# A fused token pipeline on one core: gamma product and q/k leaky ReLU moved from GpSimd to VectorE, and a new order of steps

### What was edited?

The gamma product (`ln2m`) and the leaky ReLU of q and k (`qk_lrelu`) are issued by VectorE, no longer by GpSimd. ScalarE evicts the q/k product once, to `qka`, and VectorE forms `max(0.2 z, z)` from it in one instruction, with `qka` as both inputs. The lists `head`, `steps` and `tail` are new.

```diff
             def one(st, b, m, k):   # GpSimd
-                if st == "qk_lrelu":
-                    wait_apart(pool, s["qkz_ready"], b + 1, passed["pool"])
-                    g.tensor_tensor(qk[:], qk[:], qka[:], ALU.add).then_inc(s["qk_ready"], 1)
-                if st == "ln2m":
-                    wait_apart(pool, s["on_ready"], b + 1, passed["pool"])
-                    g.tensor_tensor(o[k][:], o[k][:], bc_mid(gamma_r[:], NT), ALU.mult).then_inc(s["ong_ready"], 1)
...
             # ScalarE
-                        act.wait_ge(s["qkl_ready"], b)
-                    a.activation(qka[:], workf, ACT.Identity, bias=bqks_c[:, 1:2], scale=qkscale[:, 1:2])
-                    a.activation(qk[:], workf, ACT.Relu, bias=bqks_c[:, 2:3], scale=qkscale[:, 2:3]).then_inc(s["qkz_ready"], 1)
+                        act.wait_ge(s["qk_ready"], b)
+                    a.activation(qka[:], workf, ACT.Identity, bias=bqks_c[:], scale=qkscale[:]).then_inc(s["qkz_ready"], 1)
...
             # VectorE
+                if st == "qk_lrelu":
+                    dve.wait_ge(s["qkz_ready"], b + 1)
+                    if not first:
+                        dve.wait_ge(s["qkl_ready"], b)
+                    v.scalar_tensor_tensor(out=qk[:], in0=qka[:], scalar=LEAK, in1=qka[:], op0=ALU.mult, op1=ALU.max)\
+                        .then_inc(s["qk_ready"], 1)
...
+                if st == "ln2m":
+                    dve.wait_ge(s["on_ready"], b + 1)
+                    v.tensor_tensor(o[k][:], o[k][:], bc_mid(gamma_r[:], NT), ALU.mult).then_inc(s["ong_ready"], 1)
...
             # in the new list steps
+                 (("ln2n", 1), 0), (("ln2n", 2), 0), (("pv", 0, 2), 1), ("qk_lrelu", 2), ("mask", 2),
+                 (("mrow", 1), 1), ("conv", 3), (("ln2n", 3), 0), ("qk_high", 2), ("ln2m", 0), ("qk_low", 2),
+                 ("ln2g", 0), ("dt", 3), (("mx", 0, 0), 2), (("mx", 0, 1), 2), (("st", 1, 0), 1), (("st", 1, 1), 1),
```

More of the change, by code:

```diff
@@ L96, in token_program @@
         wqk_s, wv_s = sb("wqk_s", [P, 2 * U]), sb("wv_s", [P, C])
-        bqk_c, bqks_c = sb("bqk_c", [P, 1]), sb("bqks_c", [P, 3])
-        qkscale = sb("qkscale", [P, 3])
+        bqk_c, bqks_c = sb("bqk_c", [P, 1]), sb("bqks_c", [P, 1])
+        qkscale = sb("qkscale", [P, 1])
         bv_r, gamma_r, beta_r = sb("bv_r", [P, C]), sb("gamma_r", [P, C]), sb("beta_r", [P, C])
@@ L215, in bc_mid @@
             return ap2.unsqueeze(1).to_broadcast([ap2.shape[0], n, ap2.shape[1]])
-        steps = [(("mx", 0, 3), 1), (("st", 1, 2), 0), ("h", 2), ("t1b", 0), (("st", 1, 3), 0), (("mx", 0, 4), 1),
[10 rows of a table removed]
-                 (("mx", 1, 7), 1), (("pv", 0, 1), 1), ("bT_turn", 3), (("negmax", 1), 1), ("mask", 2),
[3 rows of a table removed]
+        steps = [("t1b", 0), ("g", 2), (("mx", 0, 7), 1), (("st", 1, 7), 0), (("negmax", 0), 1), ("y", 2),
[9 rows of a table added]
+                 (("mrow", 1), 1), ("conv", 3), (("ln2n", 3), 0), ("qk_high", 2), ("ln2m", 0), ("qk_low", 2),
[4 rows of a table added]
+                 ("scatter", -1)]
         def batch(b):
@@ L241, in token_program @@
                 (0, "cd_turn"), (0, "h"), (0, "hh"), (0, "g"), (0, "y"), (0, "ts"), (0, ("u1n", 0)), (0, "mask"),
[2 rows of a table removed]
[2 rows of a table added]
                 (1, "dt_exp"), (1, "cd_turn"), (1, "h"), (1, "hh"), (1, "g"), (1, "y"), (1, "ts"), (1, ("u1n", 0)),
[8 rows of a table removed]
-                (0, ("mrow", 1)), (1, "mask"), (1, "qk_high"), (2, "conv"), (1, ("mx", 0, 0)), (2, "dt"),
[11 rows of a table removed]
-                (1, ("st", 0, 7)), (1, ("negmax", 1)), (3, "bcdt"), (1, ("pv", 0, 0)), (1, ("mrow", 1)),
[14 rows of a table removed]
-                (2, ("mx", 1, 7)), (3, "qk_lrelu"), (4, "bT_turn"), (2, ("negmax", 1)), (0, "scatter"),
@@ L281, in token_program @@
-                (2, ("pv", 0, 1)), (3, "mask"), (2, ("mrow", 1)), (4, "conv"), (1, ("ln2n", 3)), (3, "qk_high"),
[14 rows of a table removed]
-                (4, "mask"), (4, "qk_high"), (3, ("mrow", 1)), (5, "conv"), (3, ("st", 1, 0)), (1, "scatter"),
[13 rows of a table removed]
-                (6, "bT_turn"), (4, ("negmax", 1)), (5, "mask"), (5, "qk_high"), (4, ("pv", 0, 2)), (2, "scatter"),
-                (4, ("mrow", 1)), (6, "conv"), (4, ("st", 1, 0)), (5, "qk_low"), (6, "dt"), (6, "dt_exp"),
[13 rows of a table removed]
-                (6, "mask"), (6, "qk_high"), (5, ("pv", 0, 2)), (4, "ln2g"), (5, ("mrow", 1)), (7, "conv"),
@@ L326, in token_program @@
-                (5, ("st", 1, 0)), (6, "qk_low"), (7, "dt"), (7, "dt_exp"), (6, ("mx", 0, 0)), (4, "rowid"),
-                (5, ("pv", 0, 3)), (6, ("mx", 0, 1)), (7, "cd_turn"), (5, ("st", 1, 1)), (3, "scatter"),
-                (6, ("mx", 0, 2))]
-        tail = [(6, ("mx", 0, 3)), (7, ("st", 1, 2)), (5, "h"), (7, "t1b"), (7, ("st", 1, 3)), (6, ("mx", 0, 4)),
[10 rows of a table removed]
-                (6, ("pv", 0, 1)), (4, "bT_turn"), (6, ("negmax", 1)), (5, "mask"), (5, "qk_high"), (6, ("pv", 0, 2)),
[14 rows of a table removed]
-                (5, ("negmax", 1)), (3, "bT_turn"), (5, ("pv", 0, 2)), (6, "ln2g"), (4, "mask"), (5, ("mrow", 1)),
[13 rows of a table removed]
-                (4, ("negmax", 1)), (5, "ln2g"), (4, ("pv", 0, 1)), (3, "mask"), (4, ("mrow", 1)), (3, "qk_high"),
[14 rows of a table removed]
-                (3, ("pv", 0, 1)), (1, "bT_turn"), (2, "qk_high"), (2, "mask"), (3, ("mrow", 1)), (3, ("pv", 0, 2)),
-                (1, "conv"), (2, "qk_low"), (4, "ln2g"), (1, "dt"), (2, ("mx", 0, 0)), (1, "dt_exp"), (5, "scatter"),
[30 rows of a table removed]
-                (1, "rowid"), (1, "ln3s"), (1, "gate_turn"), (2, "scatter"), (1, "pos"), (1, "scatter")]
[36 rows of a table added]
@@ new lines, in token_program @@
+                (4, "bT_turn"), (2, ("negmax", 1)), (2, ("pv", 0, 2)), (2, ("mrow", 1)), (3, "mask"), (4, "conv"),
[13 rows of a table added]
+                (3, ("pv", 0, 2)), (3, ("mrow", 1)), (4, "qk_lrelu"), (4, "mask"), (2, ("ln2n", 3)), (5, "conv"),
[14 rows of a table added]
+                (4, ("pv", 0, 2)), (5, "qk_lrelu"), (5, "mask"), (4, ("mrow", 1)), (6, "conv"), (5, "qk_high"),
[14 rows of a table added]
+                (6, "qk_lrelu"), (6, "mask"), (5, ("mrow", 1)), (7, "conv"), (4, ("ln2n", 3)), (6, "qk_high"),
[5 rows of a table added]
+        tail = [(7, "t1b"), (5, "g"), (6, ("mx", 0, 7)), (7, ("st", 1, 7)), (6, ("negmax", 0)), (5, "y"),
[38 rows of a table added]
+                (4, ("mrow", 1)), (5, ("ln2n", 3)), (3, "mask"), (3, "qk_lrelu"), (2, "conv"), (5, "ln2m"),
[34 rows of a table added]
+                (1, ("mrow", 0)), (2, ("pv", 1, 1)), (3, "gate"), (3, "gate_turn"), (2, ("pv", 1, 2)),
[11 rows of a table added]
+                (1, "ln2g"), (1, "u2_turn"), (1, "ln3s"), (1, "gate"), (1, "gate_turn"), (1, "pos"), (1, "scatter")]
@@ L578, in _ @@
             chain(g.memset(gwc[:], 0.0))
-            for i, part in enumerate((1.0, LEAK, 1.0 - LEAK)):
-                g.memset(qkscale[0:U, i:i + 1], 0.125 * part)
-                chain(g.memset(qkscale[U:P, i:i + 1], part))
+            chain(g.memset(qkscale[0:U, :], 0.125))
+            chain(g.memset(qkscale[U:P, :], 1.0))
             chain(g.memset(img[:], 0.0))
@@ L657, in _ @@
             act.wait_ge(s["mask_ready"], 1)
-            for i in range(3):
-                last = a.activation(bqks_c[:, i:i + 1], bqk_c[:], ACT.Identity, scale=qkscale[:, i:i + 1])
-            last.then_inc(s["const_act"], 1)
+            a.activation(bqks_c[:], bqk_c[:], ACT.Identity, scale=qkscale[:]).then_inc(s["const_act"], 1)
             act.wait_ge(s["const_act"], 1)
```

### What does the profiler show before the change?

How to read it: one execution, slowest core, us unless ns; L and a number is a source line. 1 busy time by engine, 2 the same in 40 slices (tenths; PEclk the granted TensorE clock), 3 DMA queues, 4 the chain that set the end, 5 groups by cost and what they waited for, 6 DMA issues and landing times. The chain is left out here.

```text
span 2240.1 us, 41959 instructions
## 1 busy us (share of the span) xinstructions
PE 2024.5 (90%) x13855; PEld 1645.0 (73%) x13855; DVE 1774.9 (79%) x5403; ACT 1224.9 (55%) x2250; POOL 1175.2 (52%) x1311
## 2 busy tenths in 40 slices
PE   1669999999999999999999999999938999999996
PEld 1347777777777777777777777777727999898885
DVE  2257778888888888888888888788856999898885
ACT  0234555555555555555555554554516877777773
POOL 3122555555555554555555555555473665555554
PEclk9679999999999999999999999999968999999998
DMA  4911211221211221211221211211116777887874
GB/s 169 371 39 48 58 48 48 54 71 48 67 49 49 62 63 49 67 49 48 66 59 49 67 48 50 62 48 47 46 37 191 208 224 255 260 256 249 257 242 176
DMA packets 163511, 243.97 MB, mean 109 GB/s; under 512 B 31039, under 2 KB 110478, under 8 KB 163296
## 3 DMA queue, kind: packets, MB, share of 16 engines
q1 hardware_dynamic: 146016, 209.46, 31.4%
q0 software_dynamic: 17280, 31.84, 4.3%
HBM read 115.95 MB, written 95.56 MB: 94 GB/s over the span
## 5 line engine op out<-in xcount | busy, mean ns | idle before, releaser
L1183 PE MATMUL pvp<-va,pT 128*128 128x129 f32 x4096 | 496.3, 275 | 2.2 <-DVE o L950 1.9
L1183 PEld LDWEIGHTS pvp<-va,pT 128*128 128x128 f32 x4096 | 481.2, 191 | 12.8 <-DVE o L950 2.1
L1354 POOL DMA_INDIRECT token_rows<-res x284 | 308.4, 1086 | 229.4 <-DVE res L1487 158.3
L735 ACT ACTIVATE pT<-stp 128x512 f32<-128x512 f32 x512 | 290.5, 597 | 216.4 <-PE stp L1157 210.6
L847 DVE TENSOR_REDUCE mxs<-mxp 128x1 f32<-128x512 f32 x512 | 335.1, 684 | 45.9 <-PE mxp L1060 42.0
L646 POOL DMA_INDIRECT expert_slots<-rows,slot_i x256 | 288.2, 1126 | 91.2 <-issue 88.0
L1540 PEld LDWEIGHTS e_yp<-w2s,hid 128*128 128x128 f32 x2272 | 295.0, 192 | 20.0 <-ACT hid L1417 0.3
L1540 PE MATMUL e_yp<-w2s,hid 128*128 128x128 f32 x2272 | 300.8, 276 | 0.0
L1060 PE MATMUL mxp<-khi,qhi 127*128 127x512 f32 x512 | 229.9, 474 | 56.8 <-DVE mxs L847 38.2
L1417 ACT ACTIVATE hid<-e_hp,b1c 128x512 f32<-128x512 f32 x284 | 195.2, 687 | 114.4 <-PE e_hp L1532 106.5
L1155 PE MATMUL stp<-qhl,klh 128*128 128x512 f32 x512 | 228.9, 447 | 2.6 <-ACT pT L735 1.5
(11 more groups left out here) (243 smaller groups left out, 4151.7 us busy)
## 6 DMA issues: line engine op xcount, KB each, us to landing
w1p<-w_parts SPq DMA_DIRECT2D x71, 512.0 KB
expert_slots<-fill SPq DMA_DIRECT2D x32, 660.0 KB, 11.2
e_rows<-expert_slots SPq DMA_DIRECT2D x71, 264.0 KB, 3.2
w2s<-in_w SPq DMA_DIRECT2D x71, 256.0 KB
xs<-in_x SPq DMA_DIRECT2D x32, 512.0 KB, 4.1
token_rows<-rows SPq DMA_DIRECT2D x32, 512.0 KB, 5.0
f_rows<-token_rows SPq DMA_DIRECT2D x32, 512.0 KB, 6.9
out<-f_cols SPq DMA_DIRECT2D x32, 512.0 KB, 7.5
```

The source lines that it names most:

```text
L735: a.activation(pT[j][:, kt, :], stp[kt % 2][:], ACT.Exp).then_inc(s["exp_ready"], 1)
L1183: last = mm(pvp[qt % 2][:, 0:VA], pT[c][:, kt, n * P:(n + 1) * P], va[k][:, kt, :], start=(kt == 0), stop=(kt == NT - 1))
L1354: g.indirect_dma_start(out=tokens, out_offset=bass.IndirectOffsetOnAxis(ap=res[n % 2][:, q, TOKEN:TOKEN + 1].bitcast(I32), axis=0), in_=re ...
```

### What were the times without the change?

| | us |
|---|---|
| three runs | 2239.50, 2240.62, 2241.61 (median 2240.62) |
| the profiled execution | 2241.87 |
| its span | 2240.1 |
| TensorE busy in the span | 2024.5 (90%) |
| VectorE busy | 1774.9 (79%) |
| ScalarE busy | 1224.9 (55%) |
| GpSimd busy | 1175.2 (52%) |

### What was expected?

TensorE was taken to set the pace, VectorE close behind. 2.2 - 0.7 + 0.2 = 1.7 us a period, times 28 = 48 us off 2241.87, less 1.25 for the profiled execution, gave 2192 us, range 2172 to 2245.

### What happened to the run time?

Run time went down by 3.9%.

The changed kernel takes 2151.88 us, the median of 4 runs (2149.40 to 2159.72), beside 2240.65 for the kernel before (4 runs, 2239.50 to 2241.61). The ratio is 0.961, with a 95% interval of 0.9585 to 0.9635. The forecast was 2192 us with a range of 2172 to 2245: the sign was right, and the two gaps that step 1 names have closed; the time lies 40 us under the forecast and 20 us under the range. The profiled execution took 2159.72 us, 82.2 less than that of before.

What follows compares the result with a forecast made beforehand.

Steps and rivals of the forecast that it cites:

- step 1: GpSimd's two passes stop holding VectorE, closing TensorE's two gaps at mx products: gain 2.2 us a period, bounds 1.3 to 2.2.
- Where the time is: TensorE sets the pace; time is only where it waits, in 28 token-part periods, not in the expert part.
- Step 2: VectorE's two added passes before dt make dt 1.2 us late, partly covered: cost 0.7 us a period, bounds 0 to 1.2.
- Step 3: ScalarE loses one eviction and frees v's PSUM tile earlier: gain 0.2 us a period, bounds 0 to 0.5.
- Step 4: GpSimd's scatter moves and t1b follows it; open term, taken as harmless, 0 us.
- A: Rival: t1b starts at the end of VectorE's block and delays dt 1.3 to 2.1 us; 2229 to 2252 us; chance 0.28.
- C: Rival: mx after v still waits, VectorE late for another reason; gain 0 to 0.5 us a period; chance 0.11.

Runs made afterwards that it cites:

- e1: Changed kernel with the old lists head, steps and tail of the kernel before: 2204.72 us, ratio 0.983 to the kernel before.
- e2: Kernel before with the new lists, both passes still on GpSimd and two evictions: 2342.68 us, ratio 1.045 to the kernel before.
- e4: Changed kernel with the gamma product alone given back to GpSimd, new order kept: 2251.32 us, ratio 1.004 to the kernel before.
- e7: Changed kernel with the gamma product left out of the computation: 2147.12 us, ratio 0.958 to the kernel before.
- e6: Changed kernel with one more two-input VectorE pass ahead of the gamma product: 2175.20 us, ratio 0.970 to the kernel before.
- e9: Changed kernel with a second q/k eviction and four GpSimd fills that move t1b behind dt: 2185.82 us, ratio 0.975 to the kernel before.
- e5: Changed kernel with a second q/k eviction, the first into a tile nobody reads: 2207.26 us, ratio 0.984 to the kernel before.
- e8: Changed kernel issuing five of the eight scatters, so that t1b comes early: 2168.34 us, ratio 0.966 to the kernel before.
- e10: Changed kernel with five of eight scatters and seven GpSimd fills ahead of t1b: 2158.05 us, ratio 0.962 to the kernel before.

### Why the prediction missed

**Where the time is (right).** The change acts in the token part, by 28 periods, and TensorE's gaps are what it closes.

**Step 1, the holds (term mis-sized: 2.2 forecast, 2.7 measured; its reason holds in part).** The two gaps closed. From the start of `v` to the first `pv` it was 4.28 us (1006.50 to 1010.78) and is 2.27: 2.0 gained, where I had 1.76. I had taken the 2.05 that the row of `v` shows as its length. The row's end is modelled: after, `v` goes from 1047.86 to 1049.59, 1.73 us, and the 0.3 between was waiting that I counted as work. From that `pv` to `conv` it was 9.05 and is 8.38, 0.67 gained, where I had 0.47. There the two `mx` gave 0.38, and `bcdt` gave 0.26, for it fell from 2.09 to 1.83 from start to start; I had put all of `bcdt` down as work. My upper bound of 2.2 was no bound, being made from such lengths. The holds did cause the wait before: with them gone L1010's successor takes 0.17. But taking them away gives only 1.1 of the 2.7 in the old order (e1), and the new order gives nearly all of it with the passes left on GpSimd (e2). What moving the gamma product buys there is that the scatter and `t1b` no longer stand behind its wait for ScalarE, which is in no term of my sum; e4, where they do, loses 3.0.

**Step 2, two passes in front of `dt` (term mis-sized: 0.7 forecast, 0.15 measured).** `conv` is ready 5.35 us after its start, here at 1063.86, and `dt` starts 0.74 later, not 1.2: the block takes 5.64 us instead of 6.0, and stands 0.1 earlier against `conv`. The read for the third `mx` ends at 1066.8, and TensorE comes to it at 1066.88. So the cover that I counted is nearly exactly used up. From `conv` to `cd_turn` TensorE takes 8.81 us, 0.15 more than before when the 0.71 of the added `mx` and `st` pair are taken off; without the gamma product (e7) it takes 8.67, so that 0.15 is the price of the lateness. What I had too large is the lateness, 1.2 for 0.74. e6 shows that the mechanism is real from this point on. The 0.2 that I had added for later copies and small DMAs shows nowhere.

**Step 3, the saved eviction (0.2 forecast, 0.4 measured, bounds 0 to 0.5).** The stretch from the q/k product to `v`, without the `st`, `mx` and `pos` products in it, is 0.41 shorter after. The eviction explains little of that. TensorE before, and in e1, which has the old order and one eviction:

```profile
1005.67 0.88 PE L1060 MATMUL mxp<-khi,qhi 127*128 127x512 f32 x2
```

```profile
1034.27 0.91 PE L1059 MATMUL mxp<-khi,qhi 127*128 127x512 f32 x2
1035.01 1.95 PE L1143 MATMUL work<-wv_s,u1T 128*128 128x128 f32 x16
```

Before, the second eviction runs from 1005.25 to 1006.45 and `v` starts 0.05 later, in no list of waits: two `mx` take 0.83 us from start to start instead of 0.47. But in e1 the only eviction ends at 1033.98, a full microsecond ahead of `v`, and two `mx` still take 0.74. The second of them starts 0.05 behind the end of VectorE's read, in both. So in the old list the second eviction cost 0.12 a period (4.38 and 4.26 in the table), and the other 0.3 came with the new order. With the new order the same eviction costs 1.05 (e9), since fewer products stand in front of `v`. My bounds of 0 to 0.5 hold in the old order and not in the new one.

**Step 4, `t1b` (0, right).** It starts behind `dt`, since three of the eight issues are held: they take 14.9 us in all, 10.1 and 4.8 of holds, where 3.2 were enough. e5 and e8 show how near the other case is: a shift of one hold, or three issues less, and A is there. I had given A 0.28. Two periods of after outside the steady stretch do collide.

**The sum.** 2.7 - 0.15 + 0.4 = 2.95 us, less 0.1 in the rest of the period: 2.85, where the forecast had 1.7. The missing 1.15 are 0.5 of step 1, 0.55 of step 2 and 0.2 of step 3, less that 0.1; they make 32 of the 40 us by which the forecast missed. The 28 periods make 80 us of the 82.2. The remaining 6.6 to the difference of the medians, 88.8, is that after's profiled execution lies 7.8 above its median and that of before 1.2.

**The range.** Its low end rested on 2.4 us a period. The bounds that I had given the three terms reach further, 2.2 - 0 + 0.5 = 2.7 or about 2165 us, and I had not used them. The measured 2.85 lies beyond these too, because step 1's bound was made as if a row's length were work. The three terms erred in one direction, which I had not allowed for.

**C (wrong in after, but it is what e1 shows).** With the old lists another VectorE instruction stands before the read, and most of the wait remains, 8.2 us in eight periods against 10.4. There the gain is 1.1, above C's 0.5.

### What carries over to other kernels?

Read a TensorE gap from start to start of the same products, once where something waits and once where nothing can, and never from a row's length: here nearly half of the missing gain was hidden in two product groups that read as busy. Operations and their order are one change: the same two moves were worth 1.1 us a period in the old order, and the new order cost 3.15 without them. Ask of each half which stretch it shortens: here the order closed the gaps, and the moves kept it from opening a larger one. Look at the granted clock of every variant, since a wait can cost more than its own length: in e2 1.4 us a period. Before a pass is put on an engine with slack, count the cover in front of the next wait; here one more pass cost 0.17 and the one after it 1.11.

### What did the runs show of the hardware?

- An indirect DMA issue of GpSimd waits for a running VectorE pass with two SBUF inputs. Where nothing else holds it, it ends 0.84 to 0.99 us behind that pass, where an unheld one takes 0.97. It can wait through several that follow each other: the longest held issue of the steady period spans three passes in after (3.82 us) and four in e6 (4.96). But it need not. In e7 it starts beside the first of two adjacent passes and ends 0.3 before the second does:

```profile
1052.75 1.67 POOL L641 DMA_INDIRECT expert_slots<-rows,slot_i  x1 [0.30 <-issue]
```

```profile
1052.36 1.22 DVE L931 TENSOR_TENSOR qkl<-qk,qkh 128x1024 fp32r<-128x1024 f32 x1
1053.50 1.22 DVE L956 TENSOR_TENSOR rows<-rows,o 128x1024 f32<-128x1024 f32 x1
```

  What decides it no run here shows. The Trainium skill ("SBUF — State Buffer", section "Who interferes with whom") infers that a tensor_tensor does not hold descriptor generation; these issues are held by one, and the measurement decides. An indirect issue also reads its slots (`slot_i`) from SBUF, so whether the descriptors or this read are held is not shown.
- A GpSimd sum that starts beside such a block waits through what is left of it (6.30 us in e8 with three passes, 4.12 in e5 with two, against 2.39), and then the first VectorE instruction with two SBUF inputs waits for it, although that one works on one column. VectorE's passes that started behind the sum went ahead of it, so who waits is not settled by who started first alone.
- In e10, GpSimd fills of SBUF hold `qk_high`, one input and one output in SBUF (0.67 us alone), and not the pass with two inputs behind it:

```profile
1022.87 1.48 DVE L932 TENSOR_SCALAR qkh<-qk 128x1024 int32<-128x1024 int32 x1
1024.27 1.21 DVE L962 TENSOR_TENSOR o<-o,gamma_r 128x1024 f32<-128x1024 f32 x1
```
